# Ten products of constants ahead of TensorE's first real product, in a graph layer with routed experts

### What is the reference?

```python
def gnn(s, adj, Wq, Wk, Wv):                 # s: [32, 256, 256]
    q, k, v = s @ Wq.T, s @ Wk.T, s @ Wv.T
    rel = adj.T[None] * einsum('bnd,bmd->bnm', q, k)
    rel = rel / norm(rel, axis=2, keepdims=True)
    return einsum('bnm,bmd->bnd', rel, v)

def ffn(x, Wg, bg, W1, W3, W2):              # 8 experts, top 2, hidden 512
    logits = xt @ Wg + bg
    top_vals, top_idx = top_k(logits, 2)
    gate_w = zeros.at[rows, top_idx].add(softmax(top_vals))
    y = sum over experts of g[:, None] * ((silu(xt @ w1) * (xt @ w3)) @ w2)

x = x + gnn(layernorm(x), adj, Wq, Wk, Wv)
x = x + ffn(layernorm(x), Wg, bg, W1, W3, W2)
```

### What was edited?

Between the wait for the three constants and the wait for Wk, ten f32 products of `ident` and `neg_part` (128x128 each) are put on TensorE. They write the first 128 columns of `bank_r`. Nobody reads the result.

```diff
--- before.py
+++ after.py
@@ -1334,6 +1334,9 @@
                                    start=False, stop=(t == GT - 1))
                 mm.then_inc(prefix_done, 1)
 
+
+            WARM = 10
+
             def by_row(n, half_no):
                 pe.wait_ge(byslot_loaded, 16 * (half_no + 1))
                 for c in range(2):
@@ -1349,6 +1352,8 @@
                 mm.then_inc(xt_done, 1)
 
             pe.wait_ge(ident_made, 3)
+            for n in range(WARM):
+                pe.matmul(rel_ps[:, 0, 0:P], ident[:, :], neg_part[:, :], start=True, stop=True)
             pe.wait_ge(wk_ready, DC)
             pe.wait_ge(wq_ready, DC)
             for c in range(DC):
```

### What does the profiler show before the change?

One profiled execution on the slowest core, in us unless ns is written; L12 is line 12 of the kernel. 1 busy time (PEld: TensorE's weight loads), 2 busy tenths in 40 slices (PEclk: granted clock), 3 DMA queues, 4 the chain that ended last, 5 costly groups with the idle time before them and its releaser, 6 DMA issues.

```text
span 940.2 us, 21437 instructions
## 1 busy us (share of the span) xinstructions
PE 898.6 (96%) x5830; PEld 810.6 (86%) x5831; DVE 474.3 (50%) x1443; ACT 465.4 (49%) x1101; POOL 548.3 (58%) x488
## 2 busy tenths in 40 slices
PE   7999999999749999999999999999999999999994
PEld 6999999899638888888888888888888888888883
DVE  4788888887555444444443343343334344334331
ACT  3788888787644434343344443334343434434341
POOL 2234888878835677776655555555555555555542
PEclk9999999999879999999999999999999999999998
DMA  8673777664543455544433333332333333333331
GB/s 292 215 252 117 108 110 120 101 117 97 116 92 52 51 56 54 56 56 51 59 56 56 56 56 55 51 56 50 56 56 56 50 56 55 52 55 56 56 51 22
DMA packets 66829, 75.85 MB, mean 81 GB/s; under 512 B 10967, under 2 KB 58199, under 8 KB 66784
## 3 DMA queue, kind: packets, MB, share of 16 engines
q0 software_dynamic: 30160, 35.69, 26.8%
q1 hardware_dynamic: 36624, 39.61, 17.8%
HBM read 39.87 MB, written 35.40 MB: 80 GB/s over the span
## 4 chain that ended last, share of the span: by engine, by line
PE 85%; DMA 5%; POOL 3%; issue 3%; DVE 2%; ACT 2%; POOLq 0%; DVEq 0%; ACTq 0%
PE bank_r L1315 23%; PE bank_g L1315 22%; PE bank_x L1315 19%; PE bank_v L1455 6%; PE bank_m L1398 4%; PE bank_v L1315 4%; PE bank_v L1438 3%; DMA out<-y,kept 2%; POOL table L599 2%; PE bank_x L1348 1%; DMA xg<-tokens,kept 1%; DMA table<-kept,kept 1%; PE bank_m L1404 1%; POOL packed L647 1%; POOL packed L650 0%
## 5 line engine op out<-in xcount | busy, mean ns | idle before, releaser
L640 POOL DMA_INDIRECT out<-y,kept x135 | 214.9, 1592 | 185.6 <-DMA out<-y,kept 68.8
L1263 DVE TENSOR_TENSOR ht_lo<-bank_v,ht_hi 128x512 fp32r<-128x512 f32 x135 | 93.4, 692 | 209.2 <-ACT ht_hi L821 209.2
L630 POOL DMA_INDIRECT xg<-tokens,kept x135 | 134.7, 998 | 95.4 <-issue 57.8
L1267 DVE TENSOR_TENSOR h<-bank_g,h 128x512 f32<-128x512 f32 x135 | 93.4, 692 | 179.1 <-PE bank_g L1315 177.4
L1315 PE MATMUL bank_r<-w_hi,ht_hi 128*128 x540 | 164.3, 304 | 11.0 <-DVE w_lo L883 9.5
L1315 PE MATMUL bank_r<-w_hi,ht_lo 128*128 x540 | 153.3, 284 | 0.0
L1315 PE MATMUL bank_r<-w_lo,ht_hi 128*128 x540 | 153.1, 283 | 0.0
L848 ACT ACTIVATE y<-bank_r,kept 128x256 f32<-128x256 f32 x135 | 64.0, 474 | 171.3 <-PE bank_r L1315 97.4
L825 ACT ACTIVATE h<-bank_x 128x512 f32<-128x512 f32 x135 | 80.7, 598 | 91.1 <-PE bank_x L1315 91.1
L1315 PE MATMUL bank_x<-up_hi,xgt_hi 128*128 x270 | 118.0, 437 | 1.0 <-DVE xgt_lo L1134 1.0
L753 ACT CAST xgt_hi<-bank_v 128x256 fp32r<-128x256 f32 x135 | 50.5, 374 | 136.5 <-PE bank_v L1438 136.5
(11 more groups left out here) (168 smaller groups left out, 1904.6 us busy)
## 6 DMA issues: line engine op xcount, KB each, us to landing
x_in<-in_x SPq DMA_DIRECT2D x32, 256.0 KB, 5.7
up_raw<-in_w SPq DMA_DIRECT2D x16, 512.0 KB, 5.4
out<-x SPq DMA_DIRECT2D x32, 256.0 KB
tokens<-xn SPq DMA_DIRECT2D x32, 256.0 KB
w_raw<-in_w SPq DMA_DIRECT2D x8, 512.0 KB, 6.0
xg<-tokens,kept POOLq DMA_INDIRECT x135
out<-y,kept POOLq DMA_INDIRECT x135, 3.8
table<-kept,kept POOLq DMA_INDIRECT x96, 5.5
```

The source lines that it names most:

```text
L630: pool.indirect_dma_start(xg[:, q, :], None, tokens_dram[0:rows, :], bass.IndirectOffsetOnAxis(gather_id[:, s.place(4):s.place(4) + 1], 0)) \
L640: pool.indirect_dma_start(out[:, :], bass.IndirectOffsetOnAxis(scatter_id[:, s.place(4):s.place(4) + 1], 0), y[:, q, :], None, compute_op= ...
L1263: dve.tensor_tensor(ht_lo[:, :, :], ht_ps, ht_hi[:, :, :], ALU.subtract).then_inc(htlo_ready, 1)
L1267: dve.tensor_tensor(h[:, :], up3_ps[:, :], h[:, :], ALU.mult).then_inc(h_ready, 1)
```

### How fast was the old version?

| | |
|---|---|
| median of 3 runs | 942.9 us (941.57 to 943.12) |
| the profiled execution's own time | 941.95 us, span 940.2 us |
| PE busy | 898.6 us (96%) |
| DVE, ACT, POOL busy | 474.3, 465.4, 548.3 us |
| mean granted TensorE clock | 0.983 |

### What was expected?

The prediction took TensorE to carry 85% of the chain that ended last. The change's own work was worth zero and an earlier clock rise 1 to 1.5 us: 942.9 - 1.1 = 941.8 us, range 939.4 to 943.5 us.

### Did it help?

Change in run time: -0.51%.

| | before | after |
|---|---|---|
| median, 9 runs each | 942.51 us (940.05 to 945.92) | 939.02 us (936.97 to 940.34) |
| ratio after/before | | 0.9949, 95% interval 0.9935 to 0.9964 |
| profiled execution | 941.95 us, span 940.2 us | 937.57 us, span 935.7 us |
| PE busy | 898.6 us | 899.0 us |
| mean granted clock | 0.983 | 0.983 |

The kernel became faster by about half a per cent: 3.5 us by the medians, 4.8 us by the ratio (0.0051 of 942.5), 3.4 to 6.1 us by its interval. The forecast was 941.8 us, 1.1 us faster.

What follows compares the result with a forecast made beforehand.

Steps and rivals of the forecast that it cites:

- any gain comes from the clock: Before TensorE's first real product: nothing is removed, the change's own work is worth zero; only TensorE's clock can move.
- running every slow early piece at the high clock: First products, transposes and products of `at` all at 2.4 GHz: a gain near 3.7 us.
- the prediction's sum: Gain if all early pieces ran at 2.4 GHz: 1.9 + 0.35 + 1.1 + 0.35, near 3.7 us.
- most of such a gain reaches the end: TensorE carries 85% of the chain that ended last, so most of a gain near 3.7 us reaches the end.
- the length of the ten products: Before the first real product: about 0.21 us each, 2.1 to 2.5 us in all, from about 2.0 to 4.5 us.
- eight first products: TensorE's first real products, taken as eight: 3.75 us, 469 ns each, where eight of nearly the same size later took 1.79.
- a gap: Between the ten products and the first real product at 6.22 us: over 1.5 us of TensorE idleness.
- a rise only in the middle of the first real products: Clock rises a few microseconds sooner, in the middle of the first eight products and the transposes: 1 to 1.5 us.
- delay nothing: The ten products end before the first real product at 6.22 us and write a bank first really used far later.
- the prediction's 1 to 1.5 us: Expected gain from the clock rising a few microseconds sooner, with the later fall kept; 1.1 us entered the forecast.
- the later low stretch was taken as kept: After the tiny products behind the first real ones, the clock's fall to about half was expected to remain.
- The way to the other side: Earlier rise puts the low stretch onto more dense batch 0 products, shifts the expert hand-over: some 944.9 us; slower, chance 0.06.

### Why was the prediction too small: the ten products are twice as long as forecast?

**The cause.** The kernel is faster (942.51 to 939.02 us, ratio 0.9949) because ten wide f32 products of constants keep TensorE streaming from 1.93 to 6.57 us, so that its clock rises to 2.4 GHz at about 6.8 us (8.1 us in a second profile) in place of 11.2 us. The first real products take 1.91 us in place of 3.75, the transposes behind them 0.44 in place of 0.85, and the first twelve large products of batch 0 take 1.53 in place of 2.53. The last of these is a second effect: before, the clock fell again just as those products began, and in both profiles of the changed kernel it did not. In all, the first batch is 3.66 us ahead at its product with `v`, and the last of the 32 batches still 3.4 us. That it is the clock and not the instructions was shown by making the ten products 8 columns wide: the same twenty records and weight loads over 4.43 us, first real products again at 3.75 us, ratio 1.0005 (0.9987 to 1.0022).

**What was right.** The prediction said that any gain comes from the clock, and that running every slow early piece at the high clock would be worth near 3.7 us. The trace shows 3.66. That the two agree so closely is partly luck: the prediction's sum leaves out 0.37 us that the tiny products and the next large ones gained, and the 0.35 us by which the first real products were held up. It also held that most of such a gain reaches the end, since TensorE carries 85% of the chain.

**What failed: the length of the ten products.** They were priced at about 0.21 us each, from a transpose of the same size, and so at 2.1 to 2.5 us in all, ending near 4.5 us with over 1.5 us of idleness behind them. They took 4.64 us. A 128x128 transpose is one record (one entry of the profile), but a 128x128 f32 product is two, of 232 ns each at the low clock. The same error stands in the name "eight first products": the source has four (two `c` times two `e`), and the profile's x8 counts their halves. Compared with the code, that count (3.75 us for four products of 256 columns, so 0.94 us each and half of it for 128 columns) would have given 0.47 us for each of the ten and an end at about 6.6 us, with no idle time. From the wrong length followed the wrong picture: a gap, a rise only in the middle of the first real products, a gain of 1.1 us. It also made the products look free: the prediction had them delay nothing, and they held the first real products up by 0.35 us in the chain. With five products, which end about where the prediction had the ten end and leave 1.7 us of idleness, the kernel in fact came out at a ratio of 0.9996 (0.9979 to 1.0013), with the first real products at 3.75 us and batch 0 only 0.2 us ahead. So for its own picture the prediction's 1 to 1.5 us were too much by the trace, though the interval of the ratio still holds them. With seven and a gap of 0.85 us the first real products still took 3.67 us.

**What failed besides: the later low stretch was taken as kept.** Before, the clock stood at half from about 14.6 to 18.0 us, right behind the tiny products (those of 1 to 9 columns that build the gate's and Wv's columns, with four transposes of Wv among them), and cost 1.5 us on the large products (1.00), the transposes (0.41) and the next products (0.12). Both profiles of the changed kernel have no such stretch. So of some 3.7 us, 2.15 come from the early rise (1.84 + 0.41 + 0.25, less 0.35 for the later start) and 1.53 from the fall that did not come.

**The way to the other side.** The prediction named a slower kernel, if the low stretch moved onto more of batch 0's products. With twelve products the low stretch did come earlier, onto the large products of batch 0 (the clock 0.54 from 12 to 14 us), but it took back only part: the kernel kept a ratio of 0.9968 (0.9947 to 0.9988). With twenty the gain was undone by the trace: the first real product waited until 9.3 us and batch 0 came 0.6 us later than in the kernel before, at a ratio of 0.9987 (0.9967 to 1.0008).

**What stays open.** Why the clock stays up through the tiny products with ten but falls behind them with seven, twelve and twenty is not settled. In both profiles with ten the tiny stretch was as long as with twelve (about 3.4 us). What differs is how long before it the clock had risen. With ten that was about 2.1 us in one profile and 1.4 us in the other, and no fall followed. With twelve it was 3.3 us, with twenty 3.8 us and with seven 0.6 us, and without unread products the rise came inside the tiny stretch; each time the clock fell. This is a pattern of a few profiles, one for each count but ten, and not shown as a cause. Since one program rose at two times 1.3 us apart, the 1.53 us of the fall that did not come may be there in some executions of the changed kernel and not in others; two of them were seen in a trace. Nor do the ratios resolve the difference between ten and twelve, nor between seven and twelve. And with fewer products both the length and the gap behind them changed, so that it is not shown which of the two lost the gain; no kernel had few products placed right ahead of the real ones.

The Trainium skill, page "TensorE: Matmul & The Clock Gate", section "What's actually happening", says that TensorE starts at half rate, that activity releases it, and that the hardware's watch does not start anew with the kernel. This case's traces agree: unread products of 232 ns a record at first, first real products of 1.73 us in place of 3.75 once the clock was up (with twelve or twenty unread products), and the rise at about 6.8 us in one execution of the changed kernel and near 8.1 us in another. Twenty records of 8 columns over 4.43 us did not release it.

### What carries over to other kernels?

Where TensorE waits for its first loads and then bounds the kernel, unread products of constants in that wait can be worth a few microseconds. Here 4.6 us of them, 128 columns wide and running on up to the first real product, gave 3.7 us; 2.5 us with a gap behind them gave nothing measurable, and 7.6 us gave nothing measurable either, as they held the real work up. Work out their length from the records of the same kind of product (two records for an f32 product, one for a transpose), by matching the profile's counts with the loops in the code. Ten products of 8 columns filled nearly the same time in the profile and gained nothing.

### What did the runs show of the hardware that was not expected?

- Twenty f32 records of 8 columns took 4.43 us, nearly as long as twenty of 128 columns (4.64 us) at the low clock. The weight loads have the same median of 333 ns in both, so they may set the pace; that was not tested. The profile calls TensorE busy in both, but only behind the wide ones had the clock risen by the first real products or soon after.
- The granted clock reads 1.00 in the windows of the first microseconds in every run, also where the same records run at half speed (3.75 us for eight records against 1.73 us with twelve unread products). In these traces the column is of use only from the first recorded fall on; before that, the mean duration of a known record tells the level.
- The moment of the rise moves by about 1.3 us between two executions of the same program (6.8 and 8.1 us), and batch 0 moved by 0.6 us with it (18.52 and 19.13 us).
